# Gate, up and output projections by seven half-depth products in place of eight, with the activation kept in memory and the down projection run by itself

## The edit

Two weight tiles of 128 rows (gate and up, or two output tiles) and the two column chunks of a half are now treated as a 2 by 2 block product over two halves of the depth, in the form with seven block products. One product is 4 depth steps x 3 passes = 12 matmuls into a single bank. VectorE makes the sums of weight blocks (4 for each pair of tiles) and of x blocks (4 for each stage and half). Products 1, 6, 7 and 4 accumulate in one bank; ScalarE copies what stands there to SBUF after 1, 6 and 7, and VectorE adds other banks to the copies. Products of the next pair of tiles are placed between them. Pair 0 of the gate stage holds the rank projection and the tail rows, pair 0 of the output stage the experts and the router. The activation is stored to `act_dram`; after the gate stage the down projection runs by itself in 11 groups of two tiles, each reading its activation back and splitting it again. One eviction now takes 1024 columns. The loops are written out in full.

```diff
+KH = KT // 2
...
+PAIRS = (FULL + 1, 1 + KT // 2)
...
+def schedule(stage):
+    at = [("P", 0, 1), ("P", 0, 2)]
+    for p in range(PAIRS[stage]):
+        more = p + 1 < PAIRS[stage]
+        at.append(("P", p, 5))
+        if stage == OUT and p == 1:
+            at.append(("LOGITS", p, 0))
+        if stage == OUT and p == 2:
+            at.append(("EXPERT", p, 0))
+        at.append(("P", p, 6))
+        if stage == GATE and p == 2:
+            at.append(("TAIL", p, 0))
+        if stage == OUT and p == 2:
+            at.append(("EXPERT", p, 1))
+        if more:
+            at.append(("P", p + 1, 1))
+        at += [("P", p, 7), ("L", p, 11)]
+        if more:
+            at.append(("P", p + 1, 2))
+        if stage == OUT and p == 1:
+            at.append(("GATES", p, 0))
+        at += [("L", p, 22), ("P", p, 4), ("L", p, 21), ("P", p, 3), ("L", p, 12)]
+    return at
...
-                def width_product(p, use, slot, stop, also_wait=None):
...
-                    for k in range(KT):
...
-                        for w, a in PASSES:
-                            width_pass(p, slot, k, w, a, start=(k == 0 and (w, a) == (HI, HI)),
-                                       stop=(stop and k == KT - 1 and w == LO))
...
+        def bank_a(p):
+            return chain_b[:, p % 2, :]
...
+        bank_b, bank_d = bc[:, 0, :], cd[:, 1, :]
...
+            def product(half, st, p, j):
+                n = step_no(half, st, p, j)
+                bank_free(half, st, p, j)
+                pe.wait_ge(w_ready, n + 1)
+                out_bank = bank_of(p, j)
+                pieces = 4 if j in (1, 2) else 2
+                opens = j in (1, 2, 5, 3)
+                for k in range(KH):
+                    if p == 0 and k % (KH // pieces) == 0:
+                        pe.wait_ge(v_ready, VS * (2 * half + st) + V_PIECES[j] + k * pieces // KH + 1)
+                    for w, a in PASSES:
+                        first, last = k == 0 and (w, a) == (HI, HI), k == KH - 1 and w == LO
+                        mm = nc.tensor.matmul(out_bank, wv[w][:, n % WRING, k * P:(k + 1) * P], x_operand(j, a, k),
+                                              start=opens and first, stop=last, skip_group_check=True)
+                mm.then_inc(product_done, 1)
...
+            def bank_free(half, st, p, j):
+                g = pair_no(half, st, p)
+                if st == OUT and p < 2 and j in (1, 2, 5, 3):
+                    duo = {1: 3, 2: (0, 1)[p], 5: 0, 3: 1}[j]
+                    pe.wait_ge(evicted, ITEMS * half + max(i for i in range(ITEMS) if i % 4 == duo) + 1)
+                if j == 1 and (p >= 2 or (st == GATE and half)):
+                    pe.wait_ge(a_read, g - 1 if p != 0 else g)
+                elif j == 2 and (p >= 2 or (st == GATE and half)):
+                    pe.wait_ge(c_read, g - 1 if p != 0 else g)
+                elif j == 5 and g:
+                    pe.wait_ge(b_read, g)
+                elif j == 3 and g:
+                    pe.wait_ge(d_read, g)
+                elif j == 6:
+                    pe.wait_ge(p1_read, g + 1)
+                elif j == 7:
+                    pe.wait_ge(u2_read, g + 1)
+                elif j == 4:
+                    pe.wait_ge(u3_read, g + 1)
...
+            def keep(half, st, p, j):
+                g, s = pair_no(half, st, p), p % 2
+                f, c = {1: (0, 0), 6: (0, 1), 7: (1, 1)}[j]
+                sc.wait_ge(product_done, produced(half, st, p, j))
...
+                copy(buf(s, f, c), bank_a(p)).then_inc({1: p1_read, 6: u2_read, 7: u3_read}[j], 1)
...
+            def take_v(half, st, p):
+                g = pair_no(half, st, p)
+                x01 = buf(p % 2, 0, 1)
+                dve.wait_ge(u2_read, g + 1)
+                add(x01, x01, bank_b).then_inc(v_read, 1)
...
+            def weight_sum(half, st, p, j):
+                f1, f2 = pair_tiles(st, p)
+                tile_arrived(dve, half, f2 if j == 5 else f1)
+                a11, a12 = raw(half, f1, 0), raw(half, f1, 1)
+                a21, a22 = raw(half, f2, 0), raw(half, f2, 1)
+                s = sums[:, p % 2, :]
+                if j == 6:
+                    dve.wait_ge(sum_ready, 4 * pair_no(half, st, p) + 1)
+                {5: lambda: add(s, a21, a22), 6: lambda: less(s, s, a11),
+                 7: lambda: less(a21, a11, a21), 3: lambda: less(s, a12, s)}[j]().then_inc(sum_ready, 1)
...
+            def prepare(half, st, j):
+                of = {1: 6, 2: 7, 5: 4, 6: 3}[j]
+                if of != 3:
+                    x_sums(half, st, of)
+                split_xs(half, st, of)
...
+            def x_sum(half, st, j, i):
...
+                    for k in ks:
+                        dve.wait_ge(x1_stored[(KH if j == 4 else 0) + k], 16 * (half + 1))
+                done = TS * (2 * half + st) + i + 1
+                before = VS * (2 * half + st)
+                if j == 5:
+                    dve.wait_ge(v_ready, before + V_PIECES[1] + 2 * i + 2)
+                    less(block_of(0, 0), block_of(0, 1), block_of(0, 0)).then_inc(t_ready, 1)
+                elif j == 6:
+                    dve.wait_ge(v_ready, before + V_PIECES[5] + i + 1)
+                    dve.wait_ge(t_ready, done + 0)
+                    less(block_of(0, 0), block_of(1, 1), block_of(0, 0)).then_inc(t_ready, 1)
+                elif j == 7:
+                    less(block_of(0, 1), block_of(1, 1), block_of(0, 1)).then_inc(t_ready, 1)
+                else:
+                    dve.wait_ge(v_ready, before + V_PIECES[2] + 2 * i + 2)
+                    dve.wait_ge(t_ready, done + 2)
+                    less(block_of(1, 0), block_of(1, 0), block_of(0, 0)).then_inc(t_ready, 1)
...
+            def store_act(half, p, c):
+                s, g = p % 2, pair_no(half, GATE, p)
+                if c == 0:
+                    pool.wait_ge(a_read, g + 1)
+                else:
+                    pool.wait_ge(act1_done, (PAIRS[GATE] - 1) * half + p)
+                pool.dma_start(act_dram[half, p - 1, :, c * CH:(c + 1) * CH], buf(s, 0, c)
+                               ).then_inc(act_stored[s][c], 16)
...
+            def evict(half, g, h):
+                i = ITEM["D", g, h]
+                dve.wait_ge(item_done, ITEMS * half + i + 1)
+                if g == 0:
+                    dve.wait_ge(acc_in[h], 16 * (half + 1))
+                else:
+                    dve.wait_ge(evicted, ITEMS * half + ITEM["D", g - 1, h] + 1)
+                add(xr[:, h, :], xr[:, h, :], DUOS[i % 4][:, :, :].rearrange("p c n -> p (c n)")).then_inc(evicted, 1)
...
```

More of the change, by code:

```diff
@@ new lines, with down_schedule @@
+ORDER = (schedule(GATE), schedule(OUT))
+STEP = tuple({e[1:]: n for n, e in enumerate(x for x in order if x[0] == "P")} for order in ORDER)
+LORA = tuple({e[1:]: n for n, e in enumerate(x for x in order if x[0] == "L" and x[1] >= FIRST_LORA[s])}
+             for s, order in enumerate(ORDER))
+STEPS = len(STEP[GATE]) + len(STEP[OUT])
+LORAS = len(LORA[GATE]) + len(LORA[OUT])
+ALL_PAIRS = sum(PAIRS)
+GROUPS = FT // 2
+GROUP_TILES = 4
+def down_schedule():
+    at = []
+    for g in range(GROUPS):
+        for h in range(KT):
+            at.append(("D", g, h))
+            if g == GROUPS - 2 and h == 4:
+                at += [("L", g, 0), ("L", g + 1, 0)]
+        if g < GROUPS - 2:
+            at.append(("L", g, 0))
+    return at
@@ new lines, with step_no, produced, lora_no @@
+VS = 18
+TS = 8
+GROUP_SPLITS = GROUP_TILES * GROUPS + CHUNKS
+REGION = {1: 0, 2: 1, 5: 2, 6: 3, 7: 4, 4: 5, 3: 6}
+ROUTE_STEPS = 11
+def step_no(half, stage, p, j):
+    return STEPS * half + len(STEP[GATE]) * stage + STEP[stage][(p, j)]
+def produced(half, stage, p, j):
+    return step_no(half, stage, p, j) + 1
+def lora_no(half, stage, p, which):
+    return LORAS * half + len(LORA[GATE]) * stage + LORA[stage][(p, which)] + 1
+def pair_no(half, stage, p):
+    return ALL_PAIRS * half + PAIRS[GATE] * stage + p
@@ L124, in cond_resid_kernel, with landed, act_stores, out_stores @@
+def landed(half, tile):
+    n = TILES * half + tile
+    return 16 * sum(DMAS.get(m % TILES, 1) for m in range(n % RING, n + 1, RING))
+def act_stores(half, p):
+    return 16 * ((PAIRS[GATE] // 2 - 1 + p % 2) * half + (p + p % 2) // 2)
+def out_stores(half, q):
+    return 16 * (2 * half + (q + 1) // 2)
+def act_region(g):
+    return REGION[1] if g == 0 else REGION[6] if g % 2 else REGION[4]
+def wd_region(g):
+    return REGION[2] if g == 0 else REGION[7] if g % 2 else REGION[3]
 def cond_resid_kernel(nc, x_t, w_gu, w_down, a_gu, b_gu, a_down, b_down, w_out, a_exp, b_exp, w_route,
@@ L158, in cond_resid_kernel, with buf @@
         lang_bias = sb("lang_bias", [P, NSEQ, EXPERTS])
[L159 to L162, removed]
         best_at = sb("best_at", [P, TT, 8], U32)
[L164 to L170, removed]
+        def buf(s, f, c):
+            return xb[:, s, f, c * CH:(c + 1) * CH]
@@ new lines, in tile_slot, with raw, pair_tiles @@
```

(252 more changed lines are left out.)

1546 lines of the change are left out of this document (799 added, 747 removed).

## What the kernel has to compute

```python
def lora_add(base, inp, A, B):          # per sequence: its own adapter
    t = jnp.einsum('bri,bni->bnr', Ab, inp)
    return base + jnp.einsum('bor,bnr->bno', Bb, t) * SCALE
gate = lora_add(jnp.einsum('bnh,fh->bnf', x, W_gate), x, A_gate, B_gate)
up = lora_add(jnp.einsum('bnh,fh->bnf', x, W_up), x, A_up, B_up)
act = jax.nn.silu(gate) * up
down = lora_add(jnp.einsum('bnf,hf->bnh', act, W_down), act, A_down, B_down)
x = x + down
base = jnp.einsum('btd,od->bto', x, W)
logits = jnp.einsum('btd,ed->bte', x, Wr) + bias[:, None, :]
topw, topi = jax.lax.top_k(logits, 2)                     # gates from their softmax
lora_out = jnp.einsum('bter,bte,eor->bto', jnp.einsum('btd,erd->bter', x, A), gates, B)
x = x + base + 2.0 * lora_out
```

## The kernel as it stood

| what | value |
|---|---|
| time, median of 3 runs | 1790.5 us (1788.99 to 1790.62) |
| the profiled execution, its span | 1791.2 us |
| PE busy, matmuls | 1765.7 us (99%), 7708 |
| DVE busy | 688.9 us (38%) |
| ACT busy | 353.5 us (20%) |
| POOL busy | 62.3 us (3%) |
| DMA moved | 111.58 MB, mean 62 GB/s |
| the chain that ended last | PE 97% |

### One profiled run, no edit

How to read it: one execution, slowest core, us unless ns; L and a number is a source line. 1 busy time by engine, 2 the same in 40 slices (tenths; PEclk the granted TensorE clock), 3 DMA queues, 4 the chain that set the end, 5 groups by cost and what they waited for, 6 DMA issues and landing times.

```text
span 1791.2 us, 21204 instructions
## 1 busy us (share of the span) xinstructions
PE 1765.7 (99%) x7708; PEld 1438.7 (80%) x7708; DVE 688.9 (38%) x1042; ACT 353.5 (20%) x558; POOL 62.3 (3%) x78
## 2 busy tenths in 40 slices
PE   7999999999999999999999999999999999999998
PEld 5888888888888888768878888888888888887786
DVE  4344244343343333462263343333343442445511
ACT  4311211211211112231141211112112112113200
POOL 3000000000000000010110000000000000002000
PEclk9999999999999999999999999999999999999999
DMA  6311111111111111011521111111111111111121
GB/s 229 107 41 52 65 40 53 65 40 53 55 36 67 51 40 55 31 69 59 197 92 67 53 38 67 51 40 53 65 40 53 41 52 65 40 48 57 35 71 59
DMA packets 43074, 111.58 MB, mean 62 GB/s; under 512 B 8066, under 2 KB 18562, under 8 KB 43042
## 3 DMA queue, kind: packets, MB, share of 16 engines
q1 hardware_dynamic: 37344, 91.39, 15.3%
q0 software_dynamic: 5696, 19.77, 3.0%
q10 hardware_dynamic: 2, 0.00, 0.0%
HBM read 102.74 MB, written 11.27 MB: 64 GB/s over the span
## 4 chain that ended last, share of the span: by engine, by line
PE 97%; issue 1%; POOL 1%; DVE 1%; POOLq 0%; ACT 0%; DVEq 0%
PE pair L444 61%; PE pair L484 26%; PE pair L464 2%; PE pair L493 2%; PE pair L667 1%; PE pair L695 1%; PE pair L505 1%; PE pair L631 1%; PE pair L596 1%; POOL wt L266 0%; DVE tmp_p L1033 0%; POOL resid L235 0%; DVE ranks L885 0%; PE pair L678 0%; DVE ldown L943 0%
## 5 line engine op out<-in xcount | busy, mean ns | idle before, releaser
L444 PE MATMUL pair<-x_hi,wt 128*128 128x512 f32 x3264 | 895.3, 391 | 13.8 <-ACT x_hi L706 11.4
L444 PEld LDWEIGHTS pair<-x_hi,wt 128*128 128x128 f32 x3264 | 613.5, 188 | 146.9 <-ACT x_hi L706 14.6
L444 PE MATMUL pair<-x_lo,wt 128*128 128x512 f32 x1632 | 501.6, 389 | 0.0
L484 PE MATMUL pair<-act,wd 128*128 128x512 f32 (+1 forms) x2080 | 482.0, 391 | 0.0
L484 PEld LDWEIGHTS pair<-act,wd 128*128 128x128 f32 (+1 forms) x2080 | 389.0, 188 | 88.1 <-issue 8.0
L444 PEld LDWEIGHTS pair<-x_lo,wt 128*128 128x128 f32 x1632 | 306.3, 188 | 65.1 <-DVE x_lo L885 0.2
L936 DVE TENSOR_TENSOR resid<-resid,pair 128x512 f32<-128x512 f32 x384 | 246.0, 684 | 238.1 <-PE pair L484 195.1
L885 DVE TENSOR_TENSOR wt<-stage,wt 128x1024 fp32r<-128x1024 f32 x102 | 124.8, 1224 | 333.8 <-ACT wt L706 331.5
L923 DVE TENSOR_TENSOR tmp_p<-tmp_s,pair 128x512 f32<-128x512 f32 x84 | 54.0, 684 | 290.1 <-PE pair L464 290.1
L706 ACT ACTIVATE wt<-stage 128x1024 fp32r<-128x1024 f32 (+2 forms) x116 | 116.3, 1009 | 159.8 <-PE pair L667 111.4
L706 ACT ACTIVATE wd<-stage 128x1024 fp32r<-128x1024 f32 x46 | 48.6, 1056 | 431.2 <-PE pair L484 430.1
(11 more groups left out here) (79 smaller groups left out, 421.1 us busy)
## 6 DMA issues: line engine op xcount, KB each, us to landing
stage<-w_gu SPq DMA_DIRECT2D x86, 512.0 KB
stage<-w_down SPq DMA_DIRECT2D x44, 512.0 KB
lb_raw<-lb_dram SPq DMA_DIRECT2D x264, 32.0 KB, 2.4
resid<-x_t POOLq DMA_DIRECT2D x16, 512.0 KB, 7.0
stage<-w_out SPq DMA_DIRECT2D x16, 512.0 KB
out<-resid POOLq DMA_DIRECT2D x14, 512.0 KB, 3.4
lb_dram<-b_gu POOLq DMA_DIRECT2D x8, 352.0 KB, 4.9
stage<-b_down SPq DMA_DIRECT2D x24, 64.0 KB
```

The costliest lines, as they stand in the source:

```text
L444: mm = nc.tensor.matmul(pair[p][:, chunk, :], wt[:, slot, w, k, :], xs[a][:, k, columns(chunk)], start=start, stop=stop)
L484: mm = nc.tensor.matmul(pair[p][:, chunk, :], weights, values[:, columns(chunk)], start=(t == 0 and i == 0), stop=last)
```

## Forecast, written ahead of the run

TensorE was taken to bound the kernel, at 228 ns a matmul: 1790.5 us, less 133 us for 584 fewer matmuls, plus 33 us leaking at stage starts, gave 1690 us, range 1655 to 1728.

## Timing with the edit

The edit saved 3.6% of the run time.

The changed kernel takes 1724.8 us (median of 4 runs, 1722.0 to 1727.0) against 1790.6 us: a ratio of 0.9635, 95% interval 0.9621 to 0.9649.

The account below looks back on a forecast made before the run.

Parts of the forecast that it names:

- 584 of 7708 matmuls are gone: Whole kernel: both halves together lose 584 matmuls at 0.228 us each, saving 133 us.
- the sum: Whole kernel: 1790.5 us before, minus 133 us for matmuls saved, plus 33 us leaking at stage starts, gives 1690 us.
- a chain in one bank is no slower: Chained products: matmuls in one bank don't look slower; 48 earlier ones took 11.04 us, 230 ns each.
- copies, sums and additions hide behind it: Steady stretches: VectorE needs 12.4 us and ScalarE 8 of a 20 us gate pair; VectorE 17 of 24 us per down group.
- The strongest way to slower: Between chained products: copies and additions don't hide, costing 207 us and ending at 1864 us; slower overall was given 0.05.
- The term for what leaks at the stage starts: Stage starts, including kernel start, routing and the turn of the halves: 33 us of the gain is lost.
- Kernel's start: Start of the kernel: 10 us more lost, where before only 137 of some 219 possible matmuls ran in 50 us.
- Two output starts: Start of the output stage in each half: 8 us lost at each.
- The starts of the down stage, the turn from one half of the tokens to the other, and routing: Down starts, turn of the halves and routing: 7 us lost together.
- VectorE's 30 us of work against 25 us of matmuls: Pair 0 of gate and output stages: sums and splits take VectorE about 30 us, against 9 products or 25 us on TensorE.

## Afterwards

### Why the prediction held, and where it was wrong

The main cause of the outcome is the one that was forecast: 584 of 7708 matmuls are gone, at an unchanged pace. In the steady stretches a matmul came every 0.227 us before (3080 in 700 us) and every 0.226 to 0.228 us after (972 in 220 us, 1537 in 350 us), so they are worth 133 us. With an eighth product put back into each pair and all else of the change kept, the kernel took 1863.1 us in place of 1724.8: 138 us for 648 matmuls. TensorE sets the pace, and half of the gain is lost again where it has to wait and where its clock is low behind a wait. That loss was forecast at half its size: the time fell inside the range only by 3 us, by the width of the range and not by the sum.

- **That a chain in one bank is no slower, and that copies, sums and additions hide behind it: right.** From 100 to 450 us and from 500 to 720 us TensorE was busy without a break. VectorE was forecast to be busy for 12.4 of 20 us in a gate pair (62%) and 17 of 24 us in a down group (71%). It was busy for 234.7 of 400 us (59%) and for 153.5 of 220 us (70%):

```profile
50.00:450.00 400.00, 398.71 (x1749) 328.66 (x1748) 234.73 (x366) 156.82 (x273) 24.04 (x43) 1.00 0.30 103
500.00:720.00 220.00, 220.00 (x972) 182.34 (x971) 153.52 (x157) 40.82 (x60) 1.19 (x2) 1.00 0.31 92
```

(Columns: length, then TensorE, its weight loads, VectorE, ScalarE and GpSimd, each with its instructions, clock, DMA.) ScalarE's 8 of 20 us (40%) came out at 156.8 of 400 us (39%). The strongest way to slower, that the copies don't hide (1864 us, a sum without the 33 us of leak), did not come about.

- **The term for what leaks at the stage starts was mis-sized: 33 us forecast, about 65 us measured.** The profiled spans give the sum: 1791.2 - 7708 x 0.2273 = 39 us beyond the matmuls at that pace before, 1723.8 - 7124 x 0.2273 = 104 us after. Its parts, mostly by the matmuls missing in 50 us against the kernel before, come to about 60 of the 65 us:
  - Kernel's start, forecast 10 us: 82 matmuls against 137, 55 x 0.227 = 12.5 us. Near.
  - Two output starts, forecast 16 us: 159 against 204 and 162 against 198, 10 + 8 us. Near, but by luck in part: about 4 of the 18 us are matmuls at half clock, which the sum did not have.
  - The starts of the down stage, the turn from one half of the tokens to the other, and routing, forecast 7 us together: this is the step that failed. The down starts alone cost 15 to 17 us: the down weights that TensorE needs first stood in the queue of loads behind adapter loads that wait for a store, and with only the first two loads of down weights moved ahead of them the kernel took 1707.4 us, 17.4 us less. The turn held 170 matmuls against 204, 7.7 us; it has the same kind of first pair as the output start, which was priced at 8 us, and had no such price. Routing left no gap of TensorE of its own.
  - Kernel's end, not in the sum: the span runs on 13.3 us behind the start of the last matmul (1710.5 us), against 8.1 us before. The last store now adds to what is in memory; that this is the cause was not tried.

- **That VectorE's 30 us of work against 25 us of matmuls holds the first pair of a stage: right, but it was only part of it.** What the sum lacked is the order in the queues: in ScalarE's queue the copy that product 7 needs stood behind a rounding that waited for VectorE, which gathered the idle time into one gap of 6.2 us. With the rounding and the work that belongs to it moved behind the copy, in the queues of ScalarE and VectorE, the kernel took 1710.5 us. The guess ahead of that run, that about 5 us of idle time would go at each such start, was wrong too: at the first output start it went only from 8.0 to 6.0 us. Part of the rest is VectorE's amount of work: with that reordering and the one of the loads together the kernel took 1694.9 us, and with three of the x sums at each of four starts shortened besides to 8 of 512 columns (VectorE 25 us less busy in all) it took 1681.6 us and TensorE's idle time fell from 44.6 to 33.2 us.

- **The clock was left out of the sum.** In the changed kernel TensorE had six idle gaps of 5.1 to 6.3 us after its first matmul. At the end of each the granted clock stood at half, 1.2 in place of 2.4 GHz, and matmuls came 0.43 us apart for 3.2 to 5.4 us; 59 matmuls ran so, which cost about 12 us (an estimate: 59 x 0.20). Behind gaps of up to 1.8 us at the output starts and the turn, with the rounding moved behind the copy, it stayed at 1.00. The Trainium skill, page "TensorE: Matmul & The Clock Gate", section "HAM oscillation — how this bites in real kernels", says that a long enough wait for data throttles the engine, so that the work behind it begins cold; this trace agrees at all six gaps of 5.1 to 6.3 us. Such a long gap is thus paid for twice. But a short gap is not always free of it: in the kernel before, behind a gap of 1.3 us at the end of each half's down projection, the clock stayed up in the first half and stood at half for 3.4 us in the second (length, busy time and matmuls, granted clock, DMA share, GB/s):

```profile
765.60:769.00 3.40, 3.40 (x15) 1.00 0.06 16
1649.70:1653.00 3.30, 3.30 (x9) 0.50 0.21 25
```

Both reorderings together gave 1694.9 us, 5 us from the forecast of 1690: in size, what the forecast had priced as a leak is about what remains when the orders of the queues are mended. Its parts are not the ones that were priced.

### What to carry to other kernels

Where TensorE is busy without a break, count matmuls: saving them pays nearly their full distance (0.214 of 0.227 us here) as long as the new work of the other engines stays below the stretch they share. Then walk through every boundary of stages for each queue separately, the queue of loads included, and ask whether the instruction that TensorE needs next stands behind one that waits for something later. Price a long idle gap with the slow clock behind it. Where idle time can't be removed, several short gaps cost less than one long one at the starts tried here.

### What the runs showed of the hardware that was not expected

Almost the same idle time cost different amounts by its form: at the first output start of the changed kernel 8.0 us with one gap of 6.2 us brought half clock; with the rounding moved behind the copy 6.0 us in four gaps of 1.25 to 1.8 us did not (mean 0.91 and 1.00 over 40 us). And 12 matmuls in a row into one bank, each with its own weight load, came at 0.228 us, the distance they had when two banks alternated.

```profile
735.00:775.00 40.00, 32.04 (x121) 0.91 0.21 84
```
